# An adapter and mixture-of-experts kernel: x's second half and an adapter factor queue behind x's first half, and w_down's high parts are made a chunk later

**Trace summary.** The page is one execution under the profiler, slowest core; times in us unless marked ns, Lnnn a source line. Parts: engine busy times, 40 slices in busy tenths (PEclk is TensorE's granted clock), DMA queues, the critical chain, the costliest instruction groups (busy, mean ns, idle before and its releaser), DMA issues.

```text
span 197.3 us, 4013 instructions
## 1 busy us (share of the span) xinstructions
PE 189.0 (96%) x1107; PEld 152.7 (77%) x1107; DVE 135.6 (69%) x402; ACT 105.0 (53%) x270; POOL 91.1 (46%) x117
## 2 busy tenths in 40 slices
PE   6899999999999999999999999999999999999990
PEld 6777779988888887678877778877777877778880
DVE  0458233687889987988898485655669656657774
ACT  2437677625465266777877656555553544444000
POOL 6000411152440057988898927777656635430000
PEclk9999999999999999999999999999999999999997
DMA  5999999999999936646433933454432221127982
GB/s 147 239 375 316 345 339 280 228 204 201 339 99 271 379 104 200 213 139 203 144 86 77 213 116 107 134 159 157 143 135 83 80 81 56 55 81 245 377 338 108
DMA packets 30736, 37.48 MB, mean 190 GB/s; under 512 B 4713, under 2 KB 26106, under 8 KB 30458
## 3 DMA queue, kind: packets, MB, share of 16 engines
q1 hardware_dynamic: 26210, 27.89, 49.7%
q0 software_dynamic: 3024, 8.98, 15.4%
q10 hardware_dynamic: 1480, 0.34, 0.8%
HBM read 23.04 MB, written 9.98 MB: 167 GB/s over the span
## 4 chain that ended last, share of the span: by engine, by line
PE 26%; SPq 18%; DMA 18%; POOL 14%; issue 13%; DVE 8%; DVEq 0%; ACT 0%; POOLq 0%
PE gate_ps L1529 14%; POOL picks L583 12%; SPq L457 10%; DMA down_short<-in_L_ffn_w_down_dram 9%; PE acc L1569 7%; DMA pick_sb<-picks 5%; DVE lane_hot L1004 3%; PE up_ps L1505 3%; SPq L461 2%; DMA rows<-h_rows,slot_token 2%; POOL rows L572 2%; PE acc L1539 1%; SPq L497 1%; DVE up_ps L939 1%; DMA picks<-y,slot_dest 1%
## 5 line engine op out<-in xcount | busy, mean ns | idle before, releaser
L1529 PE MATMUL gate_ps<-routed_gu,hg 128*128 x188 | 63.6, 461 | 0.0
L572 POOL DMA_INDIRECT rows<-h_rows,slot_token x32 | 31.8, 995 | 19.1 <-DVE slot_token L1023 11.5
L1529 PEld LDWEIGHTS gate_ps<-routed_gu,hg 128*128 128x128 f32 x188 | 32.2, 190 | 10.3 <-issue 0.2
L583 POOL DMA_INDIRECT picks<-y,slot_dest x28 | 28.6, 1021 | 22.7 <-DVE y L1160 20.3
L1160 DVE SCALAR_TENSOR_TENSOR y<-acc,weights,y 128x256 f32 x47 | 22.6, 480 | 10.2 <-PE acc L1569 4.1
L809 ACT ACTIVATE r_silu<-gate_ps 128x176 f32<-128x176 f32 x47 | 14.8, 316 | 27.5 <-PE gate_ps L1529 27.3
L1118 DVE TENSOR_TENSOR r_inner<-gate_ps,r_silu 128x112 f32<-128x112 f32 x47 | 12.8, 273 | 18.6 <-ACT r_silu L809 18.5
L545 POOL TENSOR_TENSOR shared_gu_lo<-shared_gu,gu_hi 128x256 fp32r<-128x256 f32 x10 | 7.1, 736 | 34.1 <-ACT gu_hi L642 34.1
L749 ACT ACTIVATE hg<-hs 128x256 f32 x47 | 19.4, 412 | 5.2 <-PE gate_ps L1529 1.9
L1128 DVE TENSOR_TENSOR innerT_lo<-acc,innerT_hi 128x256 fp32r<-128x256 f32 x47 | 19.5, 415 | 0.0
L816 ACT ACTIVATE innerT_hi<-acc 128x256 fp32r<-128x256 f32 x47 | 18.1, 384 | 1.2 <-PE acc L1540 1.1
(11 more groups left out here) (223 smaller groups left out, 431.0 us busy)
## 6 DMA issues: line engine op xcount, KB each, us to landing
picks<-zeros SPq DMA_DIRECT2D x1, 4096.0 KB, 21.2
pick_sb<-picks SPq DMA_DIRECT2D x7, 512.0 KB, 7.0
routed_gu<-in_L_ffn_w_gate_dram SPq DMA_DIRECT2D x8, 352.0 KB, 5.1
routed_gu<-in_L_ffn_w_up_dram SPq DMA_DIRECT2D x8, 352.0 KB, 6.3
down_short<-in_L_ffn_w_down_dram SPq DMA_DIRECT2D x2, 1024.0 KB, 19.3
y<-zeros SPq DMA_DIRECT2D x2, 1024.0 KB, 5.3
down_w<-in_L_ffn_w_down_dram SPq DMA_DIRECT2D x1, 1792.0 KB, 16.2
y<-zeros SPq DMA_DIRECT2D x12, 128.0 KB
```

The source lines that it names most:

```text
L572: nc.gpsimd.indirect_dma_start(rows[:, t % ROWS, :], None, h_rows, bass.IndirectOffsetOnAxis(ap=slot_token[:, t:t + 1], axis=0)).then_inc( ...
L583: nc.gpsimd.indirect_dma_start(picks, bass.IndirectOffsetOnAxis(ap=slot_dest[:, t:t + 1], axis=0), y[:, t % RING, :], None).then_inc(sent[ ...
L1529: mm = nc.tensor.matmul(rgu_ps[b][:, 0:2 * I], hg[:, b, k, :], routed_gu[:, bass.ds(expert[v], 1), k, :].rearrange("p o c -> p (o c)"), st ...
```

**Timings so far.**

- time, median of 3 runs: 199.09 us (198.69 to 199.43)
- profiled execution, its own time: 199.18 us
- its span: 197.3 us
- TensorE matmul busy: 189.0 us (96% of the span)
- VectorE busy: 135.6 us (69%)
- ScalarE busy: 105.0 us (53%)
- GpSimd busy: 91.1 us (46%)
- SyncE issues x's two halves at: 0.81 and 2.19 us
- SyncE issues the shared weights from, the routed weights from: 4.52, 8.88 us
- SyncE issues w_down from: 29.61 us
- mean granted TensorE clock: 0.993 of full speed

**Computes.**

```python
def cond(x, W, A, Bm, scalings, adapter_idx):
    H = einsum('btd,od->bto', x, W)
    xa = einsum('btd,brd->btr', x, A[adapter_idx])
    delta = einsum('btr,bor->bto', xa, Bm[adapter_idx])
    return H + delta * scalings[adapter_idx][:, None, None]

def ffn(h):                                   # h: tokens x 256
    probs = softmax(h @ router_w.T)
    top_vals, top_idx = top_k(probs, 4)       # normalized to sum 1
    y = einsum('eni,eih->enh', silu(h @ w_gate[e]) * (h @ w_up[e]), w_down)
    routed = sum of y over the chosen experts, weighted by top_vals
    shared = silu(h @ sh_gate) * (h @ sh_up) @ sh_down
    return routed + sigmoid(h @ sh_gate_w) * shared

out = x + ffn(cond(x, ...))
```

**Modification.** SyncE issues x's second half only when the first has landed, and then both halves of the second adapter factor; the first adapter factor moves to ScalarE's queue. The second factor is turned by TensorE behind the first `adapter_in`, into another bank, and split by itself. w_down's high parts 0 to 2 move from chunks 2, 3 and 3 to chunks 3, 3 and 4. The zeros for `y` go out after 2, 3 and 8 turned tiles of rows, where before the first went out after the last chunk's gate and up products, and the others after 4 and 8 tiles.

```diff
--- before.py
+++ after.py
@@ -68,6 +68,7 @@
     SURE = 6
     X_AT = 12
     CLEAR = ((0, 4), (4, 12), (12, RING))
+    CLEAR_AT = (2, 3, 8)
     EARLY = TILES - 4
     HOTS_AT = 30
     tiles_by = [min(TILES, AHEAD + v + (v >= SURE)) for v in range(SEGS)]
@@ -261,7 +262,7 @@
                for o in range(KD)]
         gate_ps = [ctx.enter_context(nc.psum_tensor(f"gate_ps{t}", [P, HALF], F32)) for t in range(NH)]
         up_ps = [ctx.enter_context(nc.psum_tensor(f"up_ps{t}", [P, HALF], F32)) for t in range(NH)]
-        wT_ps, abT_ps = gate_ps[0], gate_ps[1]
+        wT_ps, aT_ps, bT_ps = gate_ps[0], gate_ps[1], gate_ps[0]
         routerT_ps = up_ps[1]
         xa_ps = [up_ps[0], up_ps[1]]
         h_ps = acc
@@ -282,7 +283,8 @@
 
         x_in = [sem(f"x_in{t}") for t in range(NH)]
         cond_w_in = sem("cond_w_in")
-        cond_ab_in = sem("cond_ab_in")
+        cond_a_in = sem("cond_a_in")
+        cond_b_in = sem("cond_b_in")
         router_in = sem("router_in")
         small_in = sem("small_in")
         shared_in = sem("shared_in")
@@ -291,13 +293,16 @@
         ident_ready = sem("ident_ready")
         pool_step = sem("pool_step")
         wT_ready = sem("wT_ready")
-        abT_ready = sem("abT_ready")
+        aT_ready = sem("aT_ready")
+        bT_ready = sem("bT_ready")
         routerT_ready = sem("routerT_ready")
         xT_ready = sem("xT_ready")
         w_hi_done = sem("w_hi_done")
         w_lo_done = sem("w_lo_done")
-        ab_hi_done = sem("ab_hi_done")
-        ab_lo_done = sem("ab_lo_done")
+        a_hi_done = sem("a_hi_done")
+        a_lo_done = sem("a_lo_done")
+        b_hi_done = sem("b_hi_done")
+        b_lo_done = sem("b_lo_done")
         x_hi_done = sem("x_hi_done")
         x_lo_done = sem("x_lo_done")
         gates_w_done = sem("gates_w_done")
@@ -428,7 +433,7 @@
         def load_cond_b(engine, k):
 
             engine.dma_start(cond_b_sb[:, k, :, :],
-                             cond_b[:, k * P:(k + 1) * P, :].rearrange("a p r -> p a r")).then_inc(cond_ab_in, 16)
+                             cond_b[:, k * P:(k + 1) * P, :].rearrange("a p r -> p a r")).then_inc(cond_b_in, 16)
 
         block = ctx.enter_context(nc.Block())
 
@@ -436,10 +441,11 @@
         def _(sp):
             for t in range(NH):
                 tiles = slice(t * TPH, (t + 1) * TPH)
+                if t:
+                    sp.wait_ge(x_in[0], 16)
                 sp.dma_start(x_sb[:, tiles, :], x_tok[:, tiles, :]).then_inc(x_in[t], 16)
-                if t == 0:
-                    sp.dma_start(cond_a_sb[:], cond_a.rearrange("a r d -> (a r) d")).then_inc(cond_ab_in, 16)
-                    load_cond_b(sp, 1)
+            for k in range(KD):
+                load_cond_b(sp, k)
             sp.dma_start(shw_sb[:], sh_gate_w.rearrange("(k p) o -> p k o", p=P),
                          allow_slow_non_contiguous=True).then_inc(small_in, 16)
             sp.dma_start(idx_sb[:], adapter_idx.rearrange("(a b) -> a b", a=1).to_broadcast([P, B])).then_inc(small_in, 16)
@@ -474,10 +480,8 @@
             sp.wait_ge(segs_out, 16)
             sp.dma_start(seg_row[:], seg_table.rearrange("(o c) v -> o c v", o=1)).then_inc(segs_in, 16)
 
-            sp.wait_ge(up_ready, NH * SHARED)
             for c, (a, b) in enumerate(CLEAR):
-                if c:
-                    sp.wait_ge(tr_ready, TPH * c)
+                sp.wait_ge(tr_ready, CLEAR_AT[c])
                 sp.dma_start(y[:, a:b, :], zeros[:].unsqueeze(1).to_broadcast([P, b - a, D])).then_inc(y_zero[c], 16)
 
             for t in range(RING, TILES):
@@ -613,7 +617,7 @@
         def _(act):
 
             act.dma_start(cond_w_sb[:], cond_w.rearrange("(k p) d -> p k d", p=P)).then_inc(cond_w_in, 16)
-            load_cond_b(act, 0)
+            act.dma_start(cond_a_sb[:], cond_a.rearrange("a r d -> (a r) d")).then_inc(cond_a_in, 16)
             act.dma_start(router_sb[:], router_w).then_inc(router_in, 16)
             act.dma_start(scale_sb[:], scalings.rearrange("(a o) -> a o", o=1).unsqueeze(1)
                           .to_broadcast([NA, RANK, 1]), allow_slow_non_contiguous=True).then_inc(small_in, 16)
@@ -629,10 +633,15 @@
             act.wait_ge(wT_ready, 1)
             nc.scalar.activation(condT_hi[:, 4:8, :].rearrange("p b c -> p (b c)"), wT_ps[:, :],
                                  ACT.Copy).then_inc(w_hi_done, 1)
-            act.wait_ge(abT_ready, 1)
-            nc.scalar.activation(condT_hi[:, 0:4, :].rearrange("p b c -> p (b c)"), abT_ps[:, :],
-                                 ACT.Copy).then_inc(ab_hi_done, 1)
+            act.wait_ge(aT_ready, 1)
+            nc.scalar.activation(condT_hi[:, 0:KD, :].rearrange("p b c -> p (b c)"), aT_ps[:, 0:D],
+                                 ACT.Copy).then_inc(a_hi_done, 1)
             x_high(1)
+            act.wait_ge(bT_ready, 1)
+            nc.scalar.activation(condT_hi[:, KD:2 * KD, :].rearrange("p b c -> p (b c)"), bT_ps[:, 0:D],
+                                 ACT.Copy).then_inc(b_hi_done, 1)
+            act.wait_ge(xa_done, 1)
+            nc.scalar.activation(xa_hi[:], xa[:], ACT.Copy).then_inc(xa_hi_done, 1)
             act.wait_ge(gates_w_done, 3)
             nc.scalar.activation(gates_hl[:, :, 0:LG], gates_w[:], ACT.Copy).then_inc(gates_hi_done, 1)
 
@@ -652,11 +661,10 @@
 
             for t in range(NH):
                 cols = slice(t * HALF, (t + 1) * HALF)
-                act.wait_ge(xa_done, t + 1)
                 if t:
+                    act.wait_ge(xa_done, t + 1)
                     act.wait_ge(h_ready, t * KD)
-                nc.scalar.activation(xa_hi[:], xa[:], ACT.Copy).then_inc(xa_hi_done, 1)
-                if t:
+                    nc.scalar.activation(xa_hi[:], xa[:], ACT.Copy).then_inc(xa_hi_done, 1)
                     act.wait_ge(shared_in, 16 * 5)
                     gu, dn = shared_parts(0)
                     high_gate_up(gu)
@@ -773,17 +781,17 @@
                     if f > 0:
                         act.wait_ge(down_done, unit_of(f, 0))
                     high_down_part(parts[1])
+                if f == 4:
+                    high_down(2)
                 if f == 2:
                     high_gate_up(shared_parts(SF)[0])
                     high_down_part(None)
                 high_half(f, 1, rows)
                 if f == SF:
                     keep_tile(0)
-                if f == 2:
+                if f == 3:
                     high_down(0)
-                if f == 3:
                     high_down(1)
-                    high_down(2)
                 if f == 4:
                     high_down(3)
 
@@ -862,12 +870,12 @@
             def cond_low(blocks, ps, high, low):
 
                 dve.wait_ge(high, 1)
-                nc.vector.tensor_tensor(condT_lo[:, blocks, :].rearrange("p b c -> p (b c)"), ps[:, :],
+                nc.vector.tensor_tensor(condT_lo[:, blocks, :].rearrange("p b c -> p (b c)"), ps,
                                         condT_hi[:, blocks, :].rearrange("p b c -> p (b c)").bitcast(F32),
                                         ALU.subtract).then_inc(low, 1)
 
-            cond_low(slice(4, 8), wT_ps, w_hi_done, w_lo_done)
-            cond_low(slice(0, 4), abT_ps, ab_hi_done, ab_lo_done)
+            cond_low(slice(2 * KD, 4 * KD), wT_ps[:, :], w_hi_done, w_lo_done)
+            cond_low(slice(0, KD), aT_ps[:, 0:D], a_hi_done, a_lo_done)
             dve.wait_ge(routerT_ready, 1)
             dve.wait_ge(gates_w_done, 1)
             nc.vector.tensor_copy(gates_w[:, :, 0:E], routerT_ps[:, 0:KD * E]
@@ -898,6 +906,8 @@
                     xa_ps[t][:, :].rearrange("p (n b t) -> p n b t", n=TPH, t=TP),
                     adapter_coef[:].unsqueeze(1).unsqueeze(3).to_broadcast([P, TPH, B, TP]),
                     ALU.mult).then_inc(xa_done, 1)
+                if t == 0:
+                    cond_low(slice(KD, 2 * KD), bT_ps[:, 0:D], b_hi_done, b_lo_done)
                 dve.wait_ge(xa_hi_done, t + 1)
                 nc.vector.tensor_tensor(xa_lo[:], xa[:], xa_hi[:].bitcast(F32), ALU.subtract).then_inc(xa_lo_done, 1)
                 if t == 0:
@@ -1275,13 +1285,19 @@
                     mm = nc.tensor.transpose(wT_ps[:, (KD * k + o) * P:(KD * k + o + 1) * P],
                                              cond_w_sb[:, o, k * P:(k + 1) * P], ident[:])
             mm.then_inc(wT_ready, 1)
-            pe.wait_ge(cond_ab_in, 16 * (1 + KD))
+            pe.wait_ge(cond_a_in, 16)
             for k in range(KD):
-                nc.tensor.transpose(abT_ps[:, k * P:(k + 1) * P], cond_a_sb[:, k * P:(k + 1) * P], ident[:])
-            for o in range(KD):
-                mm = nc.tensor.transpose(abT_ps[:, (KD + o) * P:(KD + o + 1) * P],
-                                         cond_b_sb[:, o, :, :].rearrange("p a r -> p (a r)"), ident[:])
-            mm.then_inc(abT_ready, 1)
+                mm = nc.tensor.transpose(aT_ps[:, k * P:(k + 1) * P], cond_a_sb[:, k * P:(k + 1) * P], ident[:])
```

(17 more changed lines are left out.)

**Forecast.** TensorE was taken as the limit, almost without gaps from 5.60 us to the segments' end. Gains 0.2 + 0.3 + 0.3 = 0.8 us, less about 0.5 us, net 0.3: 199.1 - 0.3 = 198.8 us, range 197.7 to 200.3.

**After the run.** The kernel now needs 0.92% more time.

The changed kernel took 200.94 us (median of 4 runs, 200.35 to 202.42) against 199.26 us before (median of 4): a ratio of 1.0092, 95% interval 1.0055 to 1.0128. It is slower. Two of the first four executions ran at a mean granted TensorE clock of 0.986 and took 201.23 and 202.42 us, the other two at 0.999 and 1.000 took 200.35 and 200.66 us; the profiles here are of executions at 0.993 or more.

The account below looks back on a forecast made before the run.

Parts of the forecast that it names:

- late indices: Adapter indices landing 2 us later: nearly all reaches TensorE, time about 200.3 us; slower overall had a chance of 0.20.
- the two gains of 0.3 us: In the 200.3 us case, the gains kept at the first gathers and at the second factor's turning.
- Shared weights: Shared weights' loads slip by an estimated 2 us, charged as a loss of about 0.5 us.
- The head: Start of the kernel: at most 0.23 us back at x, and TensorE's 0.28 us wait for the second factor goes.
- ScalarE's wait for w_down: ScalarE's 2.00 us wait in chunk 2, given 0 because TensorE is busy for 8.00 of 8.00 us in 48 to 56 us.
- The first gathers: TensorE's 0.33 us wait for a row while zeros for y are written; later zeros give back 0.3 us.

**Why the prediction was wrong.**

The main cause of the slowdown is that two small tables, the shared gate's column and the adapter indices, reach VectorE 1.35 us later (12.75 us for 11.40). VectorE waits for both of them before it makes the adapter coefficients, and these stand between TensorE's first and second adapter product, so the second one starts 1.35 us later (15.69 us for 14.34). With the tables issued ahead of the new wait and all else of the change kept, the kernel took 198.69 us, 0.9968 of before. With the tables put 2.79 us late in the kernel before, and nothing of the change, it took 201.82 us, 1.0122 of before; 1.57 us of the 2.78 us that reached TensorE is its longer wait behind the tables, and the other 1.21 us had built up ahead of it, from x on, which was turned 0.61 us later.

Why the tables were late: SyncE issues in order. The wait for x's first half stands ahead of them, and so do both halves of the second factor. With the wait alone left out, they came at 11.77 us and the kernel took 199.18 us, 0.9994 of before. The tables no longer held TensorE there, but x and the first factor did (waits of 1.08 and 1.01 us), and the second adapter product started at 14.71 us, 0.37 us later than before. The other 0.37 us of the tables' lateness stayed with the two factor halves ahead of them; no run takes these away alone. The gate's column took 0.72 us to issue before, 2.15 us in the changed kernel, 4.79 us where it followed both factor halves with no wait in between, and 0.42 us where it was issued second.

The Trainium skill, DMA: Bandwidth & Descriptors, section Rules for kernel authors, says that a load whose last dimension is not contiguous turns into one descriptor for each element. The column is such a load; no run here counts its descriptors. The spread above is of one and the same load, so its own shape alone does not set how long its issue takes.

Point by point:

- The failed step is that the sum has no term for late indices. I forecast a net gain of 0.3 us (198.8 us) and named late indices only as the strongest way to slower, at 200.3 us for a slip of 2 us. The runs showed a slip of 1.35 us, all of which reached TensorE. The mechanism was the right one, down to the two waits that it lengthened (VectorE's from 0.78 to 2.26 us, TensorE's from 0.17 to 1.42 us), but I left it out of the sum. I had seen that the whole queue slips, and charged the slip to the shared weights instead. That 200.3 us lies near the measured times is partly luck: the slip was smaller, and of the two gains of 0.3 us kept in it one never arrived and the other came by another way.
- Shared weights, which the sum charged with 0.5 us: no run shows such a loss, and here they cost nothing. ScalarE came to their high parts 1.36 us later (20.24 us for 18.88), all of it the lateness from ahead, and had no wait for the load.
- The head, 0.2 + 0.3 = 0.5 us gained: none of it arrived. x was turned 0.31 us earlier (the forecast allowed 0.23 at most) and the wait for the second factor fell away, but the next product then waited 0.52 us for ScalarE's high part of the weights. With the tables early, the second adapter product still started at 14.43 us, where the kernel before had 14.34. A wait taken off TensorE was followed by the next one, on ScalarE.
- ScalarE's wait for w_down, given 0: this is the second step that failed. I had read 8.00 busy us out of 8.00 on TensorE as proof that the wait was free. From the top weights (the routing's four chosen weights of each token) to the known slots (the places of the tokens' rows in the segments) the kernel before took 69.24 - 43.86 = 25.38 us with a wait of 2.00 us, the changed one 25.00 us with none. A run with only the zeros moved, whose wait was 2.75 us, took 25.76, and five more runs without a wait took 25.00 to 25.01. The price came due some 14 us later, in the masks that VectorE makes behind ScalarE and that TensorE needs at 68 us. The trace of the kernel before showed it already: the chain of work that ended last ran through w_down's load until 53.86 us, then ScalarE and VectorE to the slots at 69.24 us.
- The Trainium skill, Perfetto Trace Analysis, section Identifying the Most-Contended Engine, says that TensorE's matmul busy share is not a good measure of how close a kernel is to its roofline, because pipelined instructions look smaller in the trace. This trace agrees that the share tells little: from the top weights to the slots TensorE's row was busy for 25.33 of 25.38 us before and for 25.00 of 25.00 us after, full both times, and yet 0.38 us came off.
- The first gathers, 0.3 us gained by later zeros: the size came out, but by luck, as the zeros were not needed for it. From the first gather's issue to the second turned tile it was 5.82 us before and 5.56 us after. With the zeros left early and w_down loaded a little sooner, so that ScalarE had no wait for it, it was 5.56 us as well, and the kernel took 198.76 us, 0.9977 of before. With the zeros alone moved it was 5.42 us, but the kernel took 199.15 us, 0.9987 of before (0.9973 to 1.0001). Counted from the top weights to the second turned tile, the kernel before took 32.50 us, the run with the zeros alone moved 32.48, and the changed kernel 31.86; every run without a wait for w_down took 31.86 to 31.88 (one trace each), with the zeros early or late. So the whole 0.64 us, 0.38 to the slots and 0.26 behind them, came where that wait was gone. That the later zeros add anything to it is not shown.

Sum by what the traces show: +1.35 - 0.64 = +0.71 us, against 199.94 - 199.32 = 0.62 us when the changed kernel was run ten times more beside the kernel before. The four first ones stood higher, at 1.68 us, two of them at a mean clock of 0.986; of all 14, the ten at 0.993 or more took 199.24 to 200.66 us, with a median of 199.94. In the pair of traces the end is 1.2 us late, 0.4 us more than the late sum into `y` at 177.23 us; the second trace of the changed kernel ended at 197.7 us, so that much varies from one execution to the next at the tail.

**What to carry to other kernels.**

When a wait is put into an in-order issuing queue, follow every load behind it to its consumer, the smallest first: here two tables of 1 and 16 KB held up a chain between two products by 1.35 us, while the large shared weights, issued 4.93 us later, cost nothing, and issuing the two ahead of the wait turned a loss of 0.5% into a gain of 0.3%. Where TensorE's row is full, a wait of another engine is not free for that reason; follow what that engine feeds until TensorE needs it, and look whether the chain that ended last runs through it. And a gain taken at one wait is only worth what the next wait in line leaves of it.

**What the runs showed of the hardware that was not expected.**

The issue of one load of 1 KB on SyncE took from 0.42 us (second in its queue) to 4.79 us (behind both halves of the second factor).

The mean granted clock of whole executions was 0.993 or more in 50 executions of the kernel before and in all 32 of three variants (the indices behind the first shared load, the zeros alone, the change without its wait). It lay between 0.985 and 0.992 in 4 of 14 executions of the changed kernel, 2 of 12 with its tables first, and 3 of 6 with late tables in the kernel before. Of these nine, eight took 200.48 to 202.72 us. No profiled execution was among them, so where in the kernel the clock fell, and why, stays open.
